# The routed descent on 32 partitions x 16 columns, with a 32x32 matrix product in every step

## What was changed

The 512 scores lie on 32 partitions x 16 columns. A step is a VectorE minimum of 32 x 16 with its sum for each partition, and a TensorE product of those 32 sums with a 32 x 32 matrix of 1/144, which leaves the total, divided by 144, on all 32 partitions in PSUM, where the next minimum reads it. One exponential serves a whole phase. Pieces of the feed-forwards are issued on TensorE between the steps (10 half-width products in the first ten steps, 20 steps with one or two products later). The first bound is formed in the feed stage, ahead of its normalised product; four ScalarE copies bring the scores from 128 x 4 to 32 x 16. A table set with both exponential and logarithm is loaded behind the Gelus. Keys and weights are computed on 128 x 4, the keys are spread by four 128 x 128 transposes, and one comparison for each of four columns gives the rank, since the tie rule is folded into a constant.

```diff
+                        if self.kind == "routed":
+                            self.opening.first_bound(eng, fv.value(run, i, "tok", 0))
...
                 for p, m in enumerate(PHASES):
+                    done("exp", p)
                     for t in range(m):
-                        eng.wait_ge(scaled, done + 1)
-                        link(eng.tensor_scalar(clipped[:, t % 2, :], raised[:, done % PHASE, :], 1.0 if t == 0 else route[:, SUM:SUM + 1], 0.0, ALU.min, ALU.add,
-                                               accum_out=route[:, SUM:SUM + 1]))
+                        if t:
+                            done("descent_summed", n - 1)
+                        eng.tensor_scalar(quad_clipped[:, n % 2, :], quad_raised, P[0:QUAD, 0, 0:1] if t else 2.0 ** 30, 0.0, ALU.min, ALU.add, accum_out=column(PART, QUAD))\
+                            .then_inc(signals["descent_clipped"], 1)
...
+                done("descent_bound", len(PHASES) + 1)
+                eng.tensor_scalar(ranks[:, LESS, :], scores[:, :], column(BOUND), 0.0, ALU.subtract, ALU.min).then_inc(signals["routed_less"], 1)
...
                 for j in range(TILES):
-                    eng.tensor_scalar(compared[:, j, 0, :], row, key, 0.0, ALU.is_gt, ALU.add, accum_out=rank[:, j, 0:1])
-                    eng.scalar_tensor_tensor(out=compared[:, j, 1, :], in0=row, scalar=key, in1=before[:, 384 - 128 * j:384 - 128 * j + N],
-                                             op0=ALU.is_equal, op1=ALU.mult, accum_out=rank[:, j, 1:2]).then_inc(rank_done, 1)
+                    ins = eng.scalar_tensor_tensor(out=compared[:, j, :], in0=P[:, 2, :], scalar=ranks[:, KEY, j:j + 1], in1=before[:, 384 - 128 * j:384 - 128 * j + N],
+                                                   op0=ALU.subtract, op1=ALU.is_gt, accum_out=ranks[:, RANK, j:j + 1])
...
+                for p in range(len(PHASES)):
+                    done("descent_less", p)
+                    eng.activation(quad_raised, quad_less, ACT.Exp, bias=descent_offset[:, :]).then_inc(signals["exp"], 1)
+                    if p == 1:
...
+                        eng.preload_act_table_set("natural_log_exp_and_others")
+                    done("descent_summed", PHASE_ENDS[p])
+                    eng.activation(column(LOG), P[:, 0, 0:1], ACT.Ln).then_inc(signals["log"], 1)
...
+                beside = {n: (hidden, n // 2, n % 2) for n in range(10)}
+                beside |= {PHASE_ENDS[1] + 2 + n: (down, n // 5, n % 5) for n in range(5 * TILES)}
+                for n in range(ITERS - 1):
+                    done("descent_clipped", n)
+                    rows = 128 if n in PHASE_ENDS else QUAD
+                    eng.matmul(P[0:rows, 0, 0:1], one_in_k[:, 0:rows], column(PART, QUAD), start=True, stop=True).then_inc(signals["descent_summed"], 1)
+                    if n in beside:
+                        piece, a, b = beside[n]
+                        piece(a, b)
+                done("routed_key", 0)
                 for j in range(TILES):
+                    ins = eng.transpose(P[:, 2, 128 * j:128 * j + 128], ranks[:, KEY, j:j + 1].broadcast_to([128, 128]), eye)
+                ins.then_inc(signals["routed_row"], 1)
```

More of the change, by code:

```diff
@@ L97, in constants @@
     bf16 = mybir.dt.np(BF16)
-    before = (np.arange(N + 384)[None, :] < 384 + p).astype(np.float32)
+    before = np.where(np.arange(N + 384)[None, :] < 384 + p, -2.0 ** -60, 0.0).astype(np.float32)
     half = np.arange(0, WIN_D, 2, dtype=np.float32)
@@ L176, in hybrid_layers @@
         zero = sb("zero", [128, 1])
-        phase_bias = sb("phase_bias", [1, PHASE])
+        descent_offset = sb("descent_offset", [32, 1])
+        one_in_k = sb("one_in_k", [32, 128])
         arena = sb("arena", [128, SLOTS, ARENA])
@@ L911, in hybrid_layers, with __init__ @@
         class Feed(Stage):
-            def __init__(self, kind, depth=0):
-                self.kind, self.depth = kind, depth
+            def __init__(self, kind, depth=0, opening=None):
+                self.kind, self.depth, self.opening = kind, depth, opening
                 self.result = "xr" if kind in SQUARED else "xn"
@@ L966, in body @@
                                 ins = eng.tensor_tensor_reduce(out=fcv(s, "tk")[:, at], in0=fcv(s, "xn")[:, at], in1=token[:, :], scale=1.0, scalar=0.0,
-                                                               op0=ALU.mult, op1=ALU.add, accum_out=stat(s, FTOK + k))
+                                                               op0=ALU.mult, op1=ALU.add, accum_out=scores[:, k:k + 1])
                             ins.then_inc(fv.tick("tok", s), 1)
@@ L986, in body @@
                     for s in range(SLOTS):
-                        if self.kind == "routed":
-                            eng.tensor_scalar(scores[:, bass.ds(i * (SLOTS * TILES) + s * TILES, TILES)], stat(s, FTOK, TILES), 1.0, None, ALU.mult)
                         if self.kind == "gates":
@@ L1034, in body @@
                     eng.wait_ge(slot_free, i * (SLOTS * TILES) + (base + SLOTS))
+                    if self.kind == "routed":
+                        self.opening.spread_highest(eng)
                     for s in range(SLOTS):
@@ L1371, in hybrid_layers @@
         RPART = [128, 128, 128, 128, LIGHT]
[L1372 to L1396, removed]
+        QUAD, COLUMNS = 32, N // 32
+        rcv = carve([("u", 5 * 512), ("compared", TILES * N), ("quad", COLUMNS), ("less", COLUMNS), ("raised", COLUMNS), ("clipped", 2 * COLUMNS)])
@@ new lines, in hybrid_layers @@
+        bound = sb("bound", [128, 4])
+        HIGHEST, BOUND, LOG, PART = range(4)
+        ranks = sb("ranks", [128, 6, TILES])
+        LESS, KEY, WEIGHT, REST, RANK, SCALE = range(6)
+        column = lambda n, rows=128: bound[0:rows, n:n + 1]
+        quad_scores, quad_less, quad_raised = (rcv(0, name)[0:QUAD, :] for name in ("quad", "less", "raised"))
+        quad_clipped = rcv(0, "clipped")[0:QUAD, :].rearrange("p (k n) -> p k n", k=2)
+        compared = rcv(0, "compared").rearrange("p (j n) -> p j n", j=TILES)
@@ L1397, in hybrid_layers @@
+        routed_hidden = lambda c, n: rcv(0, "u")[0:n, 512 * c:512 * c + 512]
         LOGK = float(np.log(np.float32(FETCH)))
         PHASES = [len(part) for part in np.array_split(np.arange(ITERS - 1), -(-(ITERS - 1) // PHASE))]
+        PHASE_ENDS = [sum(PHASES[:p + 1]) - 1 for p in range(len(PHASES))]
         ABOVE = 17.0
-        DESCENT = 5 + sum(2 + m for m in PHASES) + 3
+        OFFSET = 30.0 * float(np.log(2.0))
         class Routed(Stage):
-            def vector(self, eng, run, base):
[L1408 to L1414, removed]
-                eng.wait_ge(slot_free, base + SLOTS)
[L1417 to L1425, removed]
@@ new lines, in hybrid_layers, with first_bound @@
+            counts = {"max": 1, "routed_highest_spread": 1, "routed_quad": 1, "ones": 1, "descent_bound": len(PHASES) + 2, "descent_less": len(PHASES),
+                      "exp": len(PHASES), "descent_clipped": ITERS - 1, "descent_summed": ITERS - 1, "log": len(PHASES), "routed_less": 1, "routed_key": 1,
+                      "routed_weight": 1, "rest": 1, "routed_weighed": 1, "routed_row": 1, "routed_rank": 1, "scaled": 1, "added": 1, "gated": 5, "gelu": 5, "down": 1}
+            def first_bound(self, eng, scored):
+                done = self.waits(eng)
+                eng.wait_ge(feed["routed"][0].sem, scored)
+                eng.tensor_reduce(column(HIGHEST), scores[:, :], AX.X, ALU.max).then_inc(signals["max"], 1)
+                done("routed_highest_spread", 0)
+                eng.tensor_reduce(column(BOUND), P[:, 0, 0:128], AX.X, ALU.max).then_inc(signals["descent_bound"], 1)
+                done("descent_bound", 0)
+                eng.tensor_scalar(column(BOUND), column(BOUND), float(np.log(np.float32(N))) - LOGK, None, ALU.min).then_inc(signals["descent_bound"], 1)
+                self.less(eng, done, 0)
@@ new lines, in less, with spread_highest @@
+            def less(self, eng, done, p):
+                done("routed_quad", 0)
+                done("descent_bound", p + 1)
+                eng.tensor_scalar(quad_less, quad_scores, column(BOUND, QUAD), ABOVE, ALU.subtract, ALU.min).then_inc(signals["descent_less"], 1)
+            def spread_highest(self, eng):
+                self.waits(eng)("max", 0)
+                eng.matmul(P[:, 0, 0:128], column(HIGHEST).broadcast_to([128, 128]), eye, start=True, stop=True).then_inc(signals["routed_highest_spread"], 1)
@@ L1426, in vector @@
+            def vector(self, eng, run, base):
+                done = self.waits(eng)
+                eng.wait_ge(slot_free, base + SLOTS)
+                eng.memset(rcv(0, "u")[64:128, 2048:2560], 1.0).then_inc(signals["ones"], 1)
+                n = 0
                 for p, m in enumerate(PHASES):
+                    done("exp", p)
                     for t in range(m):
-                        eng.wait_ge(scaled, done + 1)
```

(127 more changed lines are left out.)

## The computation

```python
s = jnp.einsum('bnd,d->bn', x, routing_token)
def body(carry, _):
    a, b = carry
    a = eps * (logk - jax.nn.logsumexp((s + b) / eps, axis=-1, keepdims=True))
    b = -jax.nn.relu(s + a)
    return ((a, b), None)
(a, b), _ = jax.lax.scan(body, (a0, b0), None, length=n_iters)   # n_iters = 50, eps = 1, k = 144
scores = jnp.exp((s + a + b) / eps)
selected_scores, selected_indices = jax.lax.top_k(scores, 128)
...
return light_out + heavy_out
```

## The kernel as it stood

| | |
|---|---|
| median of 3 runs | 924.63 us (923.01 to 925.34) |
| profiled execution | 924.2 us, which is also its span (slowest of 8 cores) |
| VectorE busy | 711.7 us (77%) |
| ScalarE busy | 427.7 us (46%) |
| TensorE matmuls busy | 527.3 us (57%) |
| VectorE steps L1429 | 98, from 555.72 to 603.33 us and again up to 907.07 us |
| granted TensorE clock, 552 to 601 us / 601 to 612 us | 0.57 / 0.50 of full speed |
| from feedT (L1002, end 551.47) to the next stage (L931, 617.82) | 66.35 us |
| first step of the descent, first stage | 555.72 us |
| first step of phase 1 | behind the five Gelus (564.24 to 567.22) and two table loads of 1.28 us |
| rank comparisons, second stage | 8 passes, from 913.78 to 919.23 us |

### One profiled run, no edit

The page is one execution under the profiler, slowest core; times in us unless marked ns, Lnnn a source line. Parts: engine busy times, 40 slices in busy tenths (PEclk is TensorE's granted clock), DMA queues, the critical chain, the costliest instruction groups (busy, mean ns, idle before and its releaser), DMA issues.

```text
span 924.2 us, 16420 instructions; the slowest of 8 cores (916.8 to 924.2 us)
## 1 busy us (share of the span) xinstructions
PE 527.3 (57%) x5632; PEld 395.2 (43%) x5644; DVE 711.7 (77%) x2756; ACT 427.7 (46%) x1037; POOL 236.8 (26%) x263
## 2 busy tenths in 40 slices
PE   4899657767857677677599956015525222221521
PEld 2799335634733356247346744005524222221320
DVE  4986499779742986797646657866999999997786
ACT  2222445446511564465356629821544444331882
POOL 4563332053001520520100000002644445410000
PEclk9999687968955889799759976557655555555655
DMA  7430000000000000000000000000000000000000
GB/s 184 111 98 1 1 0 2 1 1 1 2 0 0 1 2 1 1 1 1 0 2 1 2 1 0 0 0 1 2 2 2 2 2 2 2 2 1 1 0 11
DMA packets 12602, 10.32 MB, mean 11 GB/s; under 512 B 6519, under 2 KB 11238, under 8 KB 12390
## 3 DMA queue, kind: packets, MB, share of 16 engines
q1 hardware_dynamic: 12518, 9.26, 3.7%
HBM read 9.00 MB, written 0.26 MB: 10 GB/s over the span
## 4 chain that ended last, share of the span: by engine, by line
DVE 24%; ACT 11%; PE 10%; issue 5%; POOL 1%; POOLq 0%; DVEq 0%; ACTq 0%
DVE arena L1679 11%; ACT arena L1473 6%; PE P L1335 3%; PE P L1321 3%; DVE arena L1671 2%; DVE arena L1649 2%; DVE arena L1637 2%; ACT arena L1744 1%; PE P L1311 1%; PE P L1313 1%; ACT L1473 1%; DVE arena L1429 1%; DVE arena L1594 1%; PE P L1813 1%; ACT arena L1479 1%
## 5 line engine op out<-in xcount | busy, mean ns | idle before, releaser
L1679 DVE SCALAR_TENSOR_TENSOR arena<-arena 128x33 f32<-128x33 f32 x512 | 128.5, 288 | 3.3
L1827 PE MATMUL P<-arena,masks 128*128 128x8 f32 x64 | 18.6, 365 | 118.1 <-issue 58.4
L1744 ACT ACTIVATE arena<-arena 32x256 f32<-32x256 f32 x128 | 52.8, 412 | 69.0 <-DVE arena L1649 67.8
L230 POOL TENSOR_TENSOR small<-small,minus_half 128x4 f32<-128x4 f32 x11 | 11.1, 1011 | 247.5 <-DVE small L941 239.3
L1429 DVE TENSOR_SCALAR_CACHE_REDUCE arena<-arena,route 1x512 f32<-1x512 f32 x90 | 66.0, 733 | 3.2
L1827 PEld LDWEIGHTS P<-arena,masks 128*128 128x128 f32 x64 | 15.8, 307 | 122.5 <-issue 59.3
L1473 ACT ACTIVATE arena<-arena,phase_bias 1x512 f32<-1x512 f32 x98 | 60.9, 706 | 11.3 <-DVE arena L1424 11.2
L473 PE MATMUL P<-arena 128*128 128x128 f32 (+1 forms) x448 | 53.5, 278 | 5.4 <-issue 3.6
L473 PEld LDWEIGHTS P<-arena 128*128 128x128 f32 x448 | 51.7, 192 | 7.5 <-issue 5.6
L1671 DVE STREAM_TRANSPOSE arena<-statesT 128x32 f32<-128x32 f32 x255 | 53.7, 211 | 0.0
L1594 POOL TENSOR_TENSOR arena<-arena 128x512 f32<-128x512 f32 x28 | 41.7, 1511 | 31.4 <-DVE arena L1679 30.3
(11 more groups left out here) (333 smaller groups left out, 1712.0 us busy)
## 6 DMA issues: line engine op xcount, KB each, us to landing
wqkv<-in_L_ffn_wqkv SPq DMA_DIRECT2D x1, 1536.0 KB
gwa<-in_gates_a SPq DMA_DIRECT2D x1, 1088.0 KB, 5.8
turnt<-in_rope SPq DMA_DIRECT2D x2, 512.0 KB, 7.5
masks<-in_masks SPq DMA_DIRECT2D x1, 896.0 KB, 7.8
w<-in_L_ffn_w SPq DMA_DIRECT2D x1, 682.0 KB
wwo<-in_L_ffn_wo SPq DMA_DIRECT2D x1, 512.0 KB
fw<-in_routed_w SPq DMA_DIRECT2D x1, 320.0 KB
x<-in_x SPq DMA_DIRECT2D x1, 256.0 KB, 3.1
```

Of the source, the lines that this page charges most:

```text
L1679: eng.scalar_tensor_tensor(out=scan_junk[:, 2 * odd + at % 2], in0=row, scalar=1.0, in1=matrix[:, g % 2, k], op0=ALU.mult, op1=ALU.mult, a ...
L1744: ins = eng.activation(g_blocks[rows, chunk % 2, :, PAD * block:PAD * block + PAD], g_oddT[rows, CHUNK_PAIRS * c:CHUNK_PAIRS * c + CHUNK_P ...
L1827: eng.matmul(products(chunk)[:, :, PAD], eye, g_odd[:, g % 2, CHUNK_PAIRS * c:CHUNK_PAIRS * c + CHUNK_PAIRS, PAD], start=True, stop=True)
```

## Timing with the edit

The kernel now needs 1.7% less time.

The changed kernel takes 908.28 us (median of 4 runs, 906.79 to 909.59) against 924.99 us of the kernel before. One of the four runs of the kernel before was slow (947.73 us); the median of the other three is 924.63 us, and against it the change saves 16.4 us. The ratio is 0.9825, 95% interval 0.9803 to 0.9847. The forecast was 901 us.

The account below looks back on a forecast made before the run. The prediction took the descent's step-to-step chain as the bound, with both stages on the path; 8 + 6 + 2.5 - 4.5 = 12 us a stage, 24 us for two, gave 901 us, range 886 to 916.

Parts of the forecast that it names:

- Tail: From the last logarithm to the end of the stage: 14.1 us should fall to 6, a gain of 8 a stage.
- Start of the descent: Ahead of the first step: without the row copy and the 512-wide reduction, 2.5 us a stage less.
- Phase edges: Between phases: no table loads, Gelus fit beside phase 1; about 4 us left of 10, a gain of 6.
- The bare step: One descent step, VectorE pass of about 0.26 us plus 0.48 us on TensorE: 0.74 us, 36.5 us in all.
- TensorE round trip: In every descent step: an fp32 product as two records of some 0.24 us latency, estimated at 0.48 us.
- The feed-forward pieces: Between descent steps: longer than TensorE's free time while VectorE works, so 6 us a stage is added.
- Steps and pieces together: Descent steps with feed-forward products between them: a net loss of 4.5 us a stage.
- the forecast 12 us a stage: Whole routed stage: 8 + 6 + 2.5 - 4.5 = 12 us saved, 24 us for two, all on the path.
- The forecast's way to a slower kernel: Descent: round trip at low TensorE clock behind pieces, mean step 1.15 us, kernel about 929 us; chance of slower 0.05.

## Looking back

### Why the prediction was right in direction and too large in size

The main cause of the measured 16.4 us (from 924.63 to 908.28 us) is the tail of the routed stage, that is, what follows the last logarithm of the descent. The kernel before, with nothing but that part replaced (keys on 128 x 4 instead of 1 x 512, four rank comparisons instead of eight, no turning back of a row), took 908.92 us, against 907.23 us for the full change beside it and 925.11 us before. Its two stages are 14.3 us shorter than before, those of the full change 16.4. The 32 x 16 descent, as built, is no source of the gain: from first pass to last bound it grew from 47.95 to 50.16 us. Its steps by themselves are shorter (0.584 us against 0.775), but the feed-forward products put between them cost more than that.

Point by point, for one stage:

- **Tail, forecast 8 us less: right.** It fell from 14.11 to 6.17 us, by 7.9. The size could be read from the rows, as it is VectorE passes of known length taken out of a chain.
- **Start of the descent, forecast 2.5 us less: right in sum, by two misses that cancel.** The first pass follows feedT by 0.68 us instead of 4.25, a gain of 3.6. But the feed stage grew by 0.93 us, which the forecast did not have: VectorE's instruction that prepares the scores waits for ScalarE's four copies and holds back the normalised product behind it. That leaves 2.6. The copies themselves start late (548.42), because the load of a table set of 1.28 us stands ahead of them on ScalarE (547.12 to 548.40); the copies ahead of the load were not tried.
- **Phase edges (from the last step of a phase to the first of the next), forecast 6 us less (4 left of 10): nearly right.** What 49 even steps and the pieces do not explain is 47.95 - 49 x 0.775 = 10.0 us before, and 50.16 - 49 x 0.584 - 16.9 = 4.6 after. The gain is 5.3. Most of it is the first edge, 5.90 us from pass to pass before and 2.02 after, since the five Gelus no longer stand in it; the other two went from 3.13 us to 2.03 and 2.35. With the load of the common table set (exponential and logarithm) behind the Gelus left out, the kernel took 910.86 us against 907.23; two edges of the first stage were 0.70 us longer, so the common table set gives 1.4 us of the 5.3 there, and 1.1 us in the second stage. The Trainium skill, page "ScalarE: Activation LUTs", section "Table sets: the hidden batching unit", says that one set holds both exponential and logarithm; the trace agrees, since no load stands between them once that set is in. Its section "What ACT_TABLE_LOAD costs" gives about 1283 ns for the load, and the trace has 1.28 us.
- **The bare step, forecast 0.74 us: too long.** It took 0.58 us. The failing term is the TensorE round trip, put at 0.48 us beside 0.26 us for the pass: the pass took 0.22 us and VectorE waited 0.36 us for TensorE. The forecast added two records of 0.24 us; the two records of an fp32 product overlap (0.26 us for both, by the timeline). This was worth 49 x 0.16 = 7.8 us on the good side (49 x 0.74 is 36.3 us, and not the 36.5 of the forecast, which changes little). The Trainium skill, page "TensorE: Matmul & The Clock Gate", section "Single matmul latency", gives (219 + N)/1.2 ns at the low clock for a single bf16 product on the full array, so by an estimate from that page 183 ns for one column; the trace of this case, with fp32, has 210 ns as the mean of one record.
- **The feed-forward pieces, forecast 6 us more: the step that failed.** They cost 16.9 us. A half product of the first layer (256 columns) adds 0.76 us to each of ten steps, a product of the second layer (128 columns) 0.34 us to each of 14, and a pair with the bias product 1.06 us to each of four; 7.6 + 4.7 + 4.2 makes 16.5. One more product adds 0.3 at a phase edge, and the one product left of the 20 runs while that edge is under way and costs nothing. With the pieces left out the descent took 35.46 us instead of 50.16, with six small products still in it that cost 2.2.
- Steps and pieces together were forecast 4.5 us longer and came out 7.5 longer: 49 x 0.584 + 16.9 = 45.5 against 38.0. With 0.7 us less from the edges, that is nearly the difference between the forecast 12 us a stage and the measured 8.4 and 8.0.
- **Luck.** The pieces were put 10.9 us too low a stage and the bare steps 7.8 us too high. That the total came out only 7 us off is due to these two misses, which nearly cancel; had the bare step been right, the forecast would have been some 16 us lower, at about 885 us.

Why the pieces cost so much has two parts, and both are shown. First, the next small product starts only behind the piece (piece from 555.40 for 1.22 us, product at 556.55, though its input was ready at 555.73). Of each piece 0.46 us is free and the rest is paid by the step: 1.22 us cost 0.76 and 0.80 us cost 0.34, while TensorE's idle time in a bare step is 0.32 us. Second, the pieces run at half clock: over the first ten steps TensorE was busy for 13.46 of 14 us, and its granted clock was 0.50 throughout. With the same first-layer products in one burst ahead of the steps the clock rose to 1.00 midway, the burst took 6.7 us instead of the 8.5 that its half-clock spacing gives by estimate, the descent was 2.3 and 2.7 us shorter, and the kernel took 904.10 us against 907.23. The Trainium skill, page "TensorE: Matmul & The Clock Gate", section "What's actually happening", says that the gate passes half or all of the pulses by how busy TensorE has been recently. The trace agrees for the burst; over the interleaved steps the profile has TensorE just as busy and the granted clock stayed at 0.50, and no run here tells why.

The forecast's way to a slower kernel, a mean step of 1.15 us, did not occur: the mean step with pieces was 45.5 / 49 = 0.93 us.

What stays open: the new start and the new phase edges were not tried without the 32 x 16 descent, so what they are worth by themselves is read from the traces and not from a run. Between one and two us of the kernel's gain in the runs made side by side lies outside the two stages (17.9 us by the medians, 16.4 by the stages), and its cause is open.

### What to carry to other kernels

Before a chain is cut into shorter links that pass through a second engine, count what that engine has to do beside it: work put between the links is free only about as far as that engine stands idle in a bare link (here 0.32 us of idle time in a step and 0.46 us free of each piece, against pieces of 0.8 to 1.2 us). Size such pieces by the clock of the stretch in which they will run, and not by the clock of the burst that they come from. And look at what follows a long chain before the chain itself: here 14 us of tail gave nearly all of the gain, and 48 us of descent, as built, gave none.

### What the runs showed that was not expected

- TensorE stayed at 0.50 of its clock through 14 us in which the profile has it busy for 13.46 (pieces of 256 columns between products of one column), while in a burst of five 512-column products that started at 549.97 it had 1.00 from about 554.4 on.
- A one-column fp32 product on 32 rows costs 0.36 us from VectorE to TensorE and back beyond the pass of 0.22 us, at half clock; at the full clock the step was only 0.04 us shorter (0.54 against 0.58).
- With 128 result rows instead of 32 the same product takes 0.58 us instead of 0.26 (its weight loads 0.50 instead of 0.17), which is paid at the end of every phase.
- Cutting products to 8 of their 512 columns leaves a good part of their time: five of them, ten records, took 2.31 us at half clock, where five full ones took 6.7 us, partly at the full clock.

The lines of the last two points, from the timeline of the kernel without the pieces:

```profile
568.07 2.21 PEld L1494 LDWEIGHTS P<-feedT,fw 128*128 128x128 f32 x10
568.08 2.31 PE L1494 MATMUL P<-feedT,fw 128*128 128x8 f32 x10
...
588.25 0.58 PE L1518 MATMUL P<-bound,one_in_k 32*128 32x1 f32 x2 [0.32 <-DVE arena L1430]
```
